# A recommender tower on one core: Gram products in column halves, a twelfth looked-up table, one-hots made from ids that a DMA spreads

## The chip, the cores and the metric

The kernel runs on one core of a Trainium2 chip. The metric is the device time of one execution in microseconds (us); lower is better. Engines are named as the profile names them: PE (TensorE; its weight loads stand apart as PEld), DVE (VectorE), ACT (ScalarE), POOL (GpSimd) and SP (SyncE, which here only starts DMA transfers).

## The reference

For a batch of 512, 27 embedding tables give one vector of 128 numbers each (tables of 1,000, 1,250, 12,500 and 125,000 rows). All 351 pairs of the 27 vectors are multiplied, 16 dense numbers are put behind them, and three layers follow:

```python
e = jnp.stack([tbl_0[ids[:, 0]], ..., tbl_26[ids[:, 26]]], axis=1)        # (512, 27, 128)
dot = jnp.einsum('bnd,bmd->bnm', e, e)
z = dot.reshape(512, 27 * 27)[:, idx]                                       # pairs i < j: (512, 351)
h = jnp.concatenate([z, dense_ctx], axis=1)                                 # (512, 367)
h = jnp.maximum(h @ W_top1 + b_top1, 0.0)                                   # (512, 512)
h = jnp.maximum(h @ W_top2 + b_top2, 0.0)                                   # (512, 256)
y = h @ W_top3                                                              # (512, 1)
```

Everything is float32.

## The kernel before

The batch is cut into four tiles of 128 rows. Vectors reach `embT` (vector element on partitions; batch row and table along the free axis) in two ways.

**Gathered tables (16).** POOL fetches 128 rows of a table by an indirect DMA (64 of them, L376). PE transposes groups of four tables (`transposes`, L382), DVE and ACT copy the groups to `embT` in turn (L546; group numbers that are even go to DVE, odd ones to ACT).

**Looked-up tables (11, of 8 or 10 chunks of 125 rows).** The whole table is loaded (L316 and L317, a ring of three buffers, the next load waits until the oldest table's `lo` is made). ACT rounds it to `hi` (L659), DVE makes `lo = table - hi` (L588). The ids of the table lie in one row; PE spreads that row over all partitions by a matmul (`spread_ids`, L399), ACT adds the partition's offset while it copies it out of PSUM to `idrel` (L651; for the first table DVE does, L570), and DVE compares `idrel` with the chunk's number to make a chunk's one-hot matrix (L582); the last chunk's is made by ACT (L666, L669). PE multiplies each chunk's `hi` and then `lo` by its one-hot (L417, L423) and sums them in PSUM; ACT copies the result to `embT` (L637). One-hots, `hi`, `lo` and the sums have two buffers each. The third, fourth, sixth, eighth, ninth and tenth look-up have a group of transposes ahead of them (`AT_LOOKUP`).

**Second stage.** It follows a list written by hand (`STEPS`, L224 to L237) which PE, DVE and ACT all run through. For a tile: `gram` (L446), where one matmul multiplies four batch rows' 27 vectors with themselves at once (122 x 104 outputs, of which the four blocks on the diagonal are used), in four units of eight matmuls; DVE copies the blocks of two of the four rows to `pairs` and ACT the other two (L539, eight copies each for a unit); SP then moves parts of `pairs` to other partitions by four DMAs (L346) and loads the dense numbers (L325); `h1`, `h2` and `y` are the layers (L461, L485, L496). `h1` takes first a slot that was not moved, then waits for the moved rows. The gram of the first tile waits for the memset of `embT`'s padding on DVE (L597), which stands behind DVE's last look-up work.

A float32 matmul is two records of the profile on PE (two passes), a transpose one, and a product of the look-ups (fp32r) one.

Of the kernel before, what the change touches and what calls it, by code (L numbers as in the profile page):

```python
# [76 lines left out]
def build_tower(nc, ids, ids_looked_up, dense_ctx_t, tables, W1, b1, W2, b2, W3, out):  # L77
# [39 lines left out]
    WARM = 3  # L117
# [9 lines left out]

    with ExitStack() as ctx:
# [59 lines left out]
        id_rows_loaded = sem("id_rows_loaded")  # L188
        id_rows_zeroed = sem("id_rows_zeroed")
        id_rows_ready = sem("id_rows_ready")  # L190
        pick_ready = sem("pick_ready")
        ids_spread = sem("ids_spread")
# [28 lines left out]
        def tr(t, groups):
            return [("transposes", t, g) for g in groups if (t, g) in ORDER[len(AT_LOOKUP):]]

        STEPS = tr(1, [2]) + [("gram", 0, 0)] + tr(1, [3]) + [("gram", 0, n) for n in range(1, UNITS)]  # L224
        for t in range(1, TILES - 1):
            STEPS += [("gram", t, 0)] + [("y", t - 2, None)] * (t >= 2) + [("gram", t, 1)] + tr(t + 1, [0])
            STEPS += [("gram", t, 2)] + tr(t + 1, [1]) + [("gram", t, 3), ("h1", t - 1, None)]
            if t + 1 < TILES - 1:
                STEPS += tr(t + 1, [2, 3]) + [("h2", t - 1, None)]
            else:  # L230
                STEPS += tr(t + 1, [2]) + [("h2", t - 1, None)] + tr(t + 1, [3]) + [("y", t - 1, None)]
        t = TILES - 1
        STEPS += [("gram", t, u) for u in range(UNITS)]


        STEPS += [("h1", t - 1, None), ("h1 unmoved slot", t, None), ("h2", t - 1, None), ("h1", t, None),
                  ("y", t - 1, None), ("h2", t, None), ("y", t, None)]  # L237
# [30 lines left out]
        SPARE = 2  # L268
        Y_AT = 3 * P + WIDTH

        def unit_buffer(t, n):

            if n == SPARE:
                return 2 if t < LAST else 3
            return (t + (0, 1, None, 0)[n]) % 2

        def unit_ps(t, n):

            if n == SPARE:
                return (acc[:, :, :].rearrange("p b (g c) -> p (b g) c", c=P) if t < LAST  # L280
                        else tr_ps[:, :, :, :].rearrange("p b g c -> p (b g) c"))
            return gram_ps[:, unit_buffer(t, n), :, :]

        def copied_units(t, n):

            for u in reversed(range(UNITS * t + n)):
                if unit_buffer(u // UNITS, u % UNITS) == unit_buffer(t, n):
                    return u + 1
            return 0
# [17 lines left out]
        def _(sp):  # L307
            def load_table(k):
                f, r = LOOKED_UP[k], k % RING
                if k >= RING:  # L310
# [432 lines left out]
```

## Time and profile before

| | us |
|---|---|
| median of 3 runs (lowest, highest) | 117.89 (117.34, 118.39) |
| span of the profiled execution, first to last instruction | 115.4 |
| what lies around it (median less span) | 2.5 |
| start of the first gram matmul in the span | 56.7 |
| PE busy | 108.6 (94%) |
| DVE, ACT, POOL busy | 83.7, 76.4, 67.8 |

The profiled execution has no time of its own beside its span, so the median stands for it. The page gives busy time by engine, the span in 40 slices, the DMA queues and the chain of work that ended last; the trace behind it answers with groups of instructions by line, waits, stretches and a timeline. In a timeline row several instructions of one group are merged: start, time from the first's start to the last's end, how many, and in brackets how long the engine stood idle before it and what ended that.

### The profile page before, as it was taken

How to read it: one execution, taken by the hardware profiler on the slowest of the kernel's cores; microseconds unless marked ns; L12 is line 12 of the kernel's file. 1: busy time of each engine (PE TensorE's matmuls, PEld its weight loads, DVE VectorE, ACT ScalarE, POOL GpSimd, SP SyncE). 2: the span in 40 equal slices, each digit the busy share in tenths (PEclk: the TensorE clock that was granted, in tenths of full speed). 3: DMA queues.
4: the chain of work that ended last, by engine and by line, in shares of the span. 5: the costliest groups of instructions: out<-in, count | busy, mean ns of one | idle time of the engine just before them, and what ended most of it. 6: DMA issues, size and time to landing. Idle time of an engine off the chain costs nothing.

```text
span 115.4 us, 2207 instructions
## 1 busy us (share of the span) xinstructions
PE 108.6 (94%) x729; PEld 96.9 (84%) x729; DVE 83.7 (73%) x287; ACT 76.4 (66%) x208; POOL 67.8 (59%) x72
## 2 busy tenths in 40 slices
PE   5599999999989999999799999999999989999991
PEld 4377886888768888887699899999999989999891
DVE  4699699996999996998858989542895416962121
ACT  5456997789958989984369977822778127971210
POOL 2777777777777777787777777776776000000000
PEclk9999999999999999999999999999999999999999
DMA  2898774886548769930221222221221100001000
GB/s 62 252 290 214 165 204 83 230 216 155 129 124 173 196 162 298 351 101 23 77 45 45 71 62 58 64 71 50 60 60 45 40 9 3 0 0 21 0 6 1
DMA packets 5661, 12.16 MB, mean 105 GB/s; under 512 B 2251, under 2 KB 2987, under 8 KB 5522
## 3 DMA queue, kind: packets, MB, share of 16 engines
q1 hardware_dynamic: 3580, 7.80, 25.0%
q0 software_dynamic: 2048, 4.20, 14.5%
q8 instruction: 6, 0.10, 0.4%
q14 instruction: 5, 0.04, 0.1%
q10 hardware_dynamic: 22, 0.02, 0.1%
HBM read 11.77 MB, written 0.00 MB: 102 GB/s over the span
## 4 chain that ended last, share of the span: by engine, by line
PE 70%; DVE 13%; DMA 6%; ACT 5%; issue 2%; SPq 2%
PE gram_ps L446 15%; PE acc L423 14%; PE acc L461 10%; PE acc L417 10%; DMA table<-in_tbl 6%; DVE onehot L582 5%; PE tr_ps L390 5%; PE acc L485 5%; DVE pairs L539 4%; PE gram_ps L461 3%; PE acc L446 3%; DVE lo L588 3%; ACT embT L637 2%; PE tr_ps L485 2%; PE tr_ps L446 1%
## 5 line engine op out<-in xcount | busy, mean ns | idle before, releaser
L376 POOL DMA_INDIRECT emb<-in_tbl,ids_sb x64 | 67.0, 1047 | 20.5 <-issue 19.2
L582 DVE TENSOR_SCALAR onehot<-idrel 125x512 fp32r<-125x512 f32 x81 | 29.1, 429 | 2.9 <-ACT idrel L651 2.8
L417 PE MATMUL acc<-onehot,hi 125*128 125x512 f32 x92 | 25.1, 419 | 1.0 <-DVE onehot L582 1.0
L539 DVE COPY pairs<-gram_ps 26x48 f32<-26x48 f32 (+1 forms) x96 | 19.5, 204 | 8.4 <-PE gram_ps L446 7.1
L539 ACT COPY pairs<-gram_ps 26x48 f32<-26x48 f32 (+1 forms) x96 | 18.7, 194 | 8.5 <-PE gram_ps L446 7.4
L423 PE MATMUL acc<-onehot,lo 125*128 125x512 f32 x92 | 23.4, 397 | 0.6 <-DVE lo L588 0.6
L446 PE MATMUL gram_ps<-embT 128*122 128x104 f32 x192 | 22.3, 270 | 1.2 <-ACT embT L637 0.7
L446 PEld LDWEIGHTS gram_ps<-embT 128*122 128x122 f32 x192 | 21.3, 187 | 1.7 <-ACT embT L637 0.9
L417 PEld LDWEIGHTS acc<-onehot,hi 125*128 125x128 f32 x92 | 17.7, 199 | 5.4 <-ACT hi L659 2.1
L423 PEld LDWEIGHTS acc<-onehot,lo 125*128 125x128 f32 x92 | 17.4, 191 | 5.4 <-DVE lo L588 1.8
L637 ACT COPY embT<-acc 128x512 f32<-128x512 f32 (+2 forms) x12 | 12.3, 1041 | 6.8 <-PE acc L423 6.8
L588 DVE TENSOR_TENSOR lo<-table,hi 125x256 fp32r<-125x256 f32 x46 | 16.3, 412 | 0.0
L659 ACT CAST hi<-table 125x1024 fp32r<-125x1024 f32 (+2 forms) x13 | 12.3, 949 | 3.7 <-DMA table<-in_tbl 3.7
L461 PE MATMUL acc<-pairs,w_sb 128*128 128x128 f32 x96 | 11.4, 277 | 0.0
L461 PEld LDWEIGHTS acc<-pairs,w_sb 128*128 128x128 f32 x96 | 10.9, 192 | 0.2
L390 PE MATMUL tr_ps<-ident,emb 128*128 128x128 f32 x64 | 9.4, 272 | 0.0
L390 PEld LDWEIGHTS tr_ps<-ident,emb 128*128 128x128 f32 x64 | 7.7, 142 | 0.9
L666 ACT ACTIVATE near<-idrel,chunk 125x512 f32<-125x512 f32 x11 | 8.0, 730 | 0.0
L669 ACT ACTIVATE onehot<-near 125x512 fp32r<-125x512 f32 x11 | 7.0, 633 | 0.3
L546 ACT COPY embT<-tr_ps 128x512 f32<-128x512 f32 x8 | 4.9, 610 | 3.0 <-PE tr_ps L390 2.9
L651 ACT ACTIVATE idrel<-gram_ps,base_f 125x512 f32<-125x512 f32 x10 | 6.8, 682 | 0.0
L614 DVE TENSOR_SCALAR h1T<-acc,b_sb 128x128 f32<-128x128 f32 x6 | 1.8, 347 | 5.9 <-PE acc L461 5.9
(51 smaller groups left out, 84.2 us busy)
## 6 DMA issues: line engine op xcount, KB each, us to landing
table<-in_tbl SPq DMA_DIRECT2D x8, 480.0 KB
table<-in_tbl SPq DMA_DIRECT2D x2, 600.0 KB
emb<-in_tbl,ids_sb POOLq DMA_INDIRECT x64, 3.5
w_sb<-in_W SPq DMA_DIRECT2D x1, 1024.0 KB
w_sb<-in_W SPq DMA_DIRECT2D x1, 512.0 KB, 8.9
table<-in_tbl SPq DMA_DIRECT2D x2, 240.0 KB
pairs<-pairs SPq DMA_DIRECT2D x16, 15.0 KB
table<-in_tbl SPq DMA_DIRECT2D x8, 20.0 KB
```

The costliest lines, as they stand in the source:

```text
L376: pool.indirect_dma_start(emb[:, t % EMB_RING, gathered_features.index(f), :], None, tables[f], bass.IndirectOffsetOnAxis(ids_sb[:, t, f:f ...
L390: last = nc.tensor.transpose(tr_ps[:, n % 2, k, :], emb[:, t % EMB_RING, first + k, :], ident[:, :])
L417: nc.tensor.matmul(acc[:, b, 0:batch], hi[0:ROWS_K, b, c, :], one_hot(k, c), start=(c == 0), stop=False)
L423: last = nc.tensor.matmul(acc[:, b, 0:batch], lo[0:ROWS_K, b, c, :], one_hot(k, c), start=False, stop=(c == CHS[k] - 1))
L446: last = nc.tensor.matmul(unit_ps(t, n)[0:ROWS, g, 0:WIDTH], vectors[:, QUAD * p0:QUAD * p0 + ROWS], embT[:, t, p0:p0 + SG, 1:FEATS], star ...
L461: last = nc.tensor.matmul(h1_ps(t, n), w1_sb[:, a, P * n:P * (n + 1)], pairs[:, t % 2, a + MOVED_SLOTS, :], start=(a == UNMOVED), stop=(a ...
L485: last = nc.tensor.matmul(h2_ps(t, m), w2_sb[:, c, P * m:P * (m + 1)], h1T[:, t % 2, c, :], start=(c == 0), stop=(c == H1C - 1))
L539: last = copy(pairs[QUAD * q:QUAD * q + FEATS - 1, t % 2, a:SLOTS, c0:c0 + UNITG], src.rearrange("r g a -> r a g"))
L582: nc.vector.tensor_scalar(one_hot(k, c), idrel[0:ROWS_K, b, 0:batch], float(c), None, ALU.is_equal).then_inc(onehot_by_dve, 1)
L588: last = nc.vector.tensor_tensor(lo[0:ROWS_K, b, two, :], table[0:ROWS_K, r, two, :], hi[0:ROWS_K, b, two, :], ALU.subtract)
L637: nc.scalar.copy(embT[:, tiles, :, LOOKED_UP[k]], src[:, tiles, :]).then_inc(vectors_out, 1)
L659: nc.scalar.copy(hi[0:ROWS_K, b, c, :], table[0:ROWS_K, r, c, :]).then_inc(hi_ready, 1)
```

## The change

Five parts:

- **Look-ups.** Table 9 (1,250 rows, 10 chunks) is looked up and no longer gathered: 12 look-ups, 15 gathered tables, 60 gathers. The groups of transposes have 4, 4, 4 and 3 tables, and eight of the sixteen stand between the look-ups.
- **Ids.** `spread_ids` and `idrel` are gone. A DMA reads a table's row of 512 ids for all 128 partitions (`load_ids`, 256 KB written), from SP's queue ahead of each table, for the first table from ACT's queue. DVE's one-hot takes those int32 ids, adds the partition's offset from an operand of one number per partition and compares with the chunk's number, in one instruction. ACT's `near` reads the ids too.
- **Look-up order on PE.** A `lo` matmul waits for its own two chunks of `lo`, not for the whole table's.
- **Gram.** A matmul covers two batch rows (58 x 52 outputs); two of them, written to PSUM partitions from 0 and from 64, take the place of one. The built program gives them tiles of 64 array columns, at column 0 and at column 64. A unit is 16 groups of four rows (32 matmuls), two units a tile, one PSUM buffer each; a copy moves 96 or 112 elements per partition and not 48 or 56, and there are half as many.
- **Order and ends.** `STEPS` is another list, ten warm-up matmuls stand ahead in place of three, `y` of the first three tiles is computed at once with `w3` as the weights, and the result is stored by two DMAs.

```diff
-LOOKED_UP_TABLES = [4, 6, 3, 7, 8, 5, 11, 12, 15, 20, 21]
+LOOKED_UP_TABLES = [4, 6, 3, 7, 8, 5, 11, 12, 9, 15, 20, 21]
-    WARM = 3
+    WARM = 10
-    UNITG = 8
-    WIDTH = SG * (FEATS - 1)
-    ROWS = QUAD * (SG - 1) + FEATS - 1
+    HALF = SG // 2
+    UNITG = 16
+    WIDTH = HALF * (FEATS - 1)
+    ROWS = QUAD * (HALF - 1) + FEATS - 1
...
-        AT_LOOKUP = {2: ORDER[0], 3: ORDER[1], 5: ORDER[2], 7: ORDER[3], 8: ORDER[4], 9: ORDER[5]}
+        AT_LOOKUP = {2: ORDER[0], 3: ORDER[1], 5: ORDER[2], 6: ORDER[3], 7: ORDER[4], 8: ORDER[5], 10: ORDER[6],
+                     11: ORDER[7]}
+        STEPS = [("gram", 0, 0), ("gram", 0, 1), ("transposes", 2, 0), ("gram", 1, 0), ("gram", 1, 1),
+                 ("transposes", 2, 1), ("h1", 0, None), ("transposes", 2, 2), ("h2", 0, None), ("transposes", 2, 3),
+                 ("h1", 1, None), ("gram", 2, 0), ("transposes", 3, 0), ("gram", 2, 1), ("h2", 1, None),
+                 ("transposes", 3, 1), ("transposes", 3, 2), ("h1", 2, None), ("transposes", 3, 3),
+                 ("gram", 3, 0), ("gram", 3, 1), ("h2", 2, None), ("h1 unmoved slot", 3, None), ("y", 2, None),
+                 ("h1", 3, None), ("h2", 3, None), ("y", 3, None)]
...
+            def load_ids(k):
+                if k >= RING:
+                    sp.wait_ge(near_ready, k - RING + 1)
+                    sp.wait_ge(onehot_by_dve, sum(DVE_CHS[:k - RING + 1]))
+                sp.dma_start(ids_all[:, k % RING, :],
+                             ids_looked_up[k:k + 1, :].broadcast_to([P, batch])).then_inc(ids_all_loaded[k % RING], 16)
...
-                    sp.wait_ge(lo_ready, parts_to(k - RING + 1))
+                    sp.wait_ge(lo_ready, pieces_to(k - RING + 1))
...
             for k in range(RING, NK):
+                load_ids(k)
                 load_table(k)
...
-            def spread_ids(k):
-                nc.tensor.matmul(spread_ps(k), pick[:, k:k + 1].broadcast_to([P, P]), id_rows_r[:, :],
-                                 start=True, stop=True).then_inc(ids_spread, 1)
...
-                    for n, part in enumerate(parts(k)):
-                        if c == part.start:
-                            pe.wait_ge(lo_ready, parts_to(k) + n + 1)
+                    if c % 2 == 0:
+                        pe.wait_ge(lo_ready, pieces_to(k) + c // 2 + 1)
...
                 for g in range(UNITG):
-                    p0 = SG * (UNITG * n + g)
-                    last = nc.tensor.matmul(unit_ps(t, n)[0:ROWS, g, 0:WIDTH], vectors[:, QUAD * p0:QUAD * p0 + ROWS],
-                                            embT[:, t, p0:p0 + SG, 1:FEATS], start=True, stop=True)
+                    for h in range(2):
+                        p0 = SG * (UNITG * n + g) + HALF * h
+                        last = nc.tensor.matmul(unit_ps(t, n)[P // 2 * h:P // 2 * h + ROWS, g, 0:WIDTH],
+                                                vectors[:, QUAD * p0:QUAD * p0 + ROWS],
+                                                embT[:, t, p0:p0 + HALF, 1:FEATS], start=True, stop=True)
...
+                if 0 < t < LAST:
+                    pe.wait_ge(relu2_by_act, t)
+                    pe.wait_ge(relu2_by_dve, t)
...
-                if k == 0:
-                    dve.wait_ge(first_idrel_ready, 1)
-                else:
-                    dve.wait_ge(idrel_ready, k)
+                dve.wait_ge(ids_all_loaded[r], 16 * (k // RING + 1))
...
-                    nc.vector.tensor_scalar(one_hot(k, c), idrel[0:ROWS_K, b, 0:batch], float(c), None,
-                                            ALU.is_equal).then_inc(onehot_by_dve, 1)
+                    nc.vector.tensor_scalar(one_hot(k, c), ids_all[0:ROWS_K, r, :], base_f[0:ROWS_K, own(k)], float(c),
+                                            ALU.add, ALU.is_equal).then_inc(onehot_by_dve, 1)
...
-                if k >= 1:
-                    act.wait_ge(ids_spread, k + 1)
-                    nc.scalar.activation(idrel[0:ROWS_K, b, 0:batch], spread_ps(k)[0:ROWS_K, :],
-                                         ACT.Identity, bias=base_f[0:ROWS_K, own(k)]).then_inc(idrel_ready, 1)
```

Where the rows stand now. Names: `onehot`, `lo`, `hi` as above; `table` and `ids_all` are what SP loads; `gram_ps`, `acc` and `tr_ps` are PSUM; `w_sb` are the layers' weights.

SP's queue at the start, before:

```order
L319 DMA ids_sb<-in_ids 128x108
L316 DMA table<-in_tbl 120x512
L317 DMA table<-in_tbl 5x512
L316 DMA table<-in_tbl 120x512
L317 DMA table<-in_tbl 5x512
L316 DMA table<-in_tbl 120x1024
L317 DMA table<-in_tbl 5x1024
```

and now:

```order
L301 DMA ids_sb<-in_ids 128x108
L298 DMA table<-in_tbl 120x512
L299 DMA table<-in_tbl 5x512
L298 DMA table<-in_tbl 120x512
L299 DMA table<-in_tbl 5x512
L287 DMA ids_all<-in_ids_looked_up 128x512
L298 DMA table<-in_tbl 120x1024
L299 DMA table<-in_tbl 5x1024
```

The second table (the 120x1024) stands behind an id load of 128 x 512 numbers; the first table's id load is on ACT's queue.

DVE from the last look-up to the first gram copies, before:

```order
L582 TENSOR_SCALAR onehot<-idrel 125x512 x7
L588 TENSOR_TENSOR lo<-table,hi 125x256 x4
L595 MEMSET pairs 128x2x128
L596 MEMSET pairs 128x2x128
L597 MEMSET embT 128x512x5
L546 COPY embT<-tr_ps 128x128x4
```

and now:

```order
L545 TENSOR_SCALAR onehot<-ids_all,base_f 125x512 x7
L551 TENSOR_TENSOR lo<-table,hi 125x256 x4
L519 COPY embT<-tr_ps 128x128x4
L558 MEMSET pairs 128x2x128
L559 MEMSET pairs 128x2x128
L560 MEMSET embT 128x512x5
```

A copy of transposes now stands between the last `lo` and the memsets that the first gram waits for.

PE around the layers of the third tile and the gram of the fourth, before:

```order
L446 MATMUL gram_ps<-embT 122x104 x16
L446 MATMUL tr_ps<-embT 122x104 x8
L446 MATMUL gram_ps<-embT 122x104 x8
L461 MATMUL acc<-pairs,w_sb 128x128 x16
L461 MATMUL gram_ps<-pairs,w_sb 128x128 x4
L485 MATMUL tr_ps<-h1T,w_sb 128x128 x8
L461 MATMUL gram_ps<-pairs,w_sb 128x128 x12
```

and now:

```order
L425 MATMUL gram_ps<-embT 58x52 x32
L464 MATMUL acc<-h1T,w_sb 128x128 x8
L378 MATMUL tr_ps<-ident,emb 128x128 x8
L444 MATMUL acc<-pairs,w_sb 128x128 x16
L378 MATMUL tr_ps<-ident,emb 128x128 x3
L425 MATMUL gram_ps<-embT 58x52 x64
L464 MATMUL tr_ps<-h1T,w_sb 128x128 x8
L444 MATMUL gram_ps<-pairs,w_sb 128x128 x4
L474 MATMUL tr_ps<-h2T,w_sb 1x128 x6
L444 MATMUL gram_ps<-pairs,w_sb 128x128 x12
```

Before, the whole gram of the fourth tile stood between the third tile's gram and its `h1`; now the `h1` of the third tile follows that tile's own gram with an `h2` and eight transposes between. Ahead of the fourth tile's moved rows (the x12) stood 16 + 4 + 8 matmuls of two records; now 8 + 4 + 6.

## Rows read from the trace of the kernel before

**Rows 1.** Busy time of each engine by stretch: its length, busy us, clock, DMA share, GB/s.
```profile
core 0: us, PE busy (x) PEld busy (x) DVE busy (x) ACT busy (x) POOL busy (x), PEclk, DMA share, GB/s
4.76:13.36 8.60, 8.03 (x27) 6.29 (x28) 7.67 (x23) 6.52 (x12) 6.77 (x7) 1.00 0.87 235
13.36:53.40 40.04, 39.45 (x184) 31.88 (x182) 38.14 (x109) 35.18 (x47) 31.50 (x29) 1.00 0.68 180
66.10:112.60 46.50, 46.04 (x414) 45.62 (x414) 25.51 (x112) 24.97 (x113) 17.59 (x19) 1.00 0.14 35
```

**Rows 2.** Groups of instructions by line and shape: busy us, mean ns, idle before.
```profile
L582 DVE TENSOR_SCALAR onehot<-idrel 125x512 fp32r<-125x512 f32 x81 | 29.1, 429 | 2.9 <-ACT idrel L651 2.8
L567 DVE CAST id_rows_r<-id_rows 11x512 fp32r<-11x512 int32 x1 | 0.4, 415 | 0.7 <-DMA id_rows<-in_ids_looked_up 0.7
L570 DVE TENSOR_SCALAR idrel<-gram_ps,base_f 125x512 f32<-125x512 f32 x1 | 0.8, 752 | 1.0 <-PE gram_ps L399 1.0
L546 DVE COPY embT<-tr_ps 128x512 f32<-128x512 f32 x8 | 5.4, 675 | 0.1
L446 PE MATMUL gram_ps<-embT 128*122 128x104 f32 x192 | 22.3, 270 | 1.2 <-ACT embT L637 0.7 <-issue 0.3 <-DVE pairs L539 0.2
L461 PE MATMUL acc<-pairs,w_sb 128*128 128x128 f32 x96 | 11.4, 277 | 0.0
L539 DVE COPY pairs<-gram_ps 26x56 f32<-26x56 f32 x48 | 10.0, 209 | 0.7
L539 DVE COPY pairs<-gram_ps 26x48 f32<-26x48 f32 x48 | 9.5, 198 | 7.7 <-PE gram_ps L446 7.1
```

**Rows 3.** Timeline of the first look-ups (start us, us, engine, line, what).
```profile
9.58 0.62 ACT L659 CAST hi<-table 125x512 fp32r<-125x512 f32 x1 [1.50 <-DMA table<-in_tbl]
13.36 3.22 DVE L582 TENSOR_SCALAR onehot<-idrel 125x512 fp32r<-125x512 f32 x9 [0.93 <-ACT idrel L651]
16.50 1.75 DVE L588 TENSOR_TENSOR lo<-table,hi 125x256 fp32r<-125x256 f32 x5
```

**Rows 4.** Timeline around the last look-up and the first gram.
```profile
49.75 1.98 PE L423 MATMUL acc<-onehot,lo 125*128 125x512 f32 x8
51.97 1.42 DVE L588 TENSOR_TENSOR lo<-table,hi 125x256 fp32r<-125x256 f32 x4
54.42 2.19 DVE L597 MEMSET embT<- 128x2560 f32 x1 [0.48 <-issue]
56.69 1.78 PEld L446 LDWEIGHTS gram_ps<-embT 128*122 128x122 f32 x16 [0.90 <-ACT embT L637]
```

**Rows 5.** Timeline of the second stage, PE alone.
```profile
82.39 0.60 PE L390 MATMUL tr_ps<-ident,emb 128*128 128x128 f32 x4
82.83 1.85 PE L446 MATMUL acc<-embT 128*122 128x104 f32 x16
80.24 0.52 PE L496 MATMUL acc<-w_sb,h2T 128*128 128x1 f32 x4
100.83 3.75 PE L461 MATMUL acc<-pairs,w_sb 128*128 128x128 f32 x32
107.39 2.92 PE L461 MATMUL gram_ps<-pairs,w_sb 128*128 128x128 f32 x24
```

**Rows 6.** Timeline of the second stage: moves of rows, and the end.
```profile
66.07 3.47 SPq L346 DMA_DIRECT2D pairs<-pairs  x4
70.95 0.63 SPq L325 DMA_DIRECT2D pairs<-in_ctx_t  x2
74.18 3.01 SPq L346 DMA_DIRECT2D pairs<-pairs  x4
78.46 0.65 SPq L325 DMA_DIRECT2D pairs<-in_ctx_t  x2
101.24 1.72 DVE L539 COPY pairs<-gram_ps 26x48 f32<-26x48 f32 x8
110.51 2.03 PE L485 MATMUL acc<-h1T,w_sb 128*128 128x128 f32 x16
113.41 0.16 DVE L623 COPY y_sb<-gram_ps 128x2 f32<-128x2 f32 x1 [0.47 <-PE gram_ps L496]
```

More of the change, by code:

```diff
@@ L187, in build_tower @@
         onehot_by_act = sem("onehot_by_act")
[L188 to L192, printed above, removed]
+        ids_all_loaded = [sem(f"ids_all_loaded{r}") for r in range(RING)]
         hi_ready = sem("hi_ready")
@@ L218, in build_tower @@
         ORDER = [(t, g) for t in range(TILES) for g in range(NFG)]
-        AT_LOOKUP = {2: ORDER[0], 3: ORDER[1], 5: ORDER[2], 7: ORDER[3], 8: ORDER[4], 9: ORDER[5]}
[L221 to L229, printed above, removed]
-            else:
[L231 to L237, printed above, removed]
+        AT_LOOKUP = {2: ORDER[0], 3: ORDER[1], 5: ORDER[2], 6: ORDER[3], 7: ORDER[4], 8: ORDER[5], 10: ORDER[6],
+                     11: ORDER[7]}
+        assert TILES == 4 and len(AT_LOOKUP) == 2 * NFG
+        STEPS = [("gram", 0, 0), ("gram", 0, 1), ("transposes", 2, 0), ("gram", 1, 0), ("gram", 1, 1),
[4 more added lines that the diff above has]
+                 ("h1", 3, None), ("h2", 3, None), ("y", 3, None)]
         MOVES = QUADS
@@ L267, in build_tower @@
         LAST = TILES - 1
[L268 to L275, printed above, removed]
         def unit_ps(t, n):
[L279 to L282, printed above, removed]
+            return gram_ps[:, n, :, :]
         def copied_units(t, n):
[L286 to L289, printed above, removed]
+            return max(UNITS * (t - 1) + n + 1, 0)
         def h1_ps(t, n):
-            return acc[:, n // 2, P * (n % 2):P * (n % 2 + 1)] if t < LAST else gram_ps[:, n // 2, 4 * (n % 2), :]
+            return (acc[:, n // 2, P * (n % 2):P * (n % 2 + 1)] if t < LAST
+                    else gram_ps[:, n // 2, 8 * (n % 2):8 * (n % 2) + 2, :]
+                    .rearrange("p g c -> p (g c)"))
         def h2_ps(t, m):
@@ L319, in _ @@
             sp.dma_start(ids_sb[:, :, :], ids.rearrange("(p t) f -> p t f", t=TILES)).then_inc(ids_loaded, 16)
-            for k in range(RING):
+            load_table(0)
+            for k in range(1, RING):
+                load_ids(k)
                 load_table(k)
@@ L331, in _ @@
             for k in range(RING, NK):
+                load_ids(k)
                 load_table(k)
@@ L431, in gram @@
                     pe.wait_ge(pads_zeroed, 1)
-                if t == 0 and n == SPARE:
+                if t == 1 and n == 0:
                     pe.wait_ge(vectors_out, NK + 1)
@@ L528, in _ @@
                 elif kind == "y":
-                    y(t)
+                    y(range(LAST) if t < LAST else [t])
         def move_pairs(copy, t, n, s):
@@ L660, in _ @@
                     if n == 0:
-                        if k == 0:
-                            act.wait_ge(first_idrel_ready, 1)
-                        else:
-                            act.wait_ge(idrel_ready, k)
-                        nc.scalar.activation(near[0:ROWS_K, 0:batch], idrel[0:ROWS_K, b, 0:batch], ACT.Square,
-                                             bias=chunk[0:ROWS_K, own(k)]).then_inc(near_ready, 1)
+                        act.wait_ge(ids_all_loaded[r], 16 * (k // RING + 1))
+                        if k >= 1:
+                            act.wait_ge(onehot_by_act, k)
+                        nc.scalar.activation(near[0:ROWS_K, :], ids_all[0:ROWS_K, r, :], ACT.Square,
+                                             bias=base_near[0:ROWS_K, own(k)]).then_inc(near_ready, 1)
                 act.wait_ge(near_ready, k + 1)
@@ L712 @@
     tiles = ids.shape[0] // P
-    by_group = ids.reshape(QUADS, P // QUADS, tiles, -1).transpose(1, 0, 2, 3).reshape(P, tiles, -1)
+    by_group = ids.reshape(tiles, QUADS, P // QUADS, -1).transpose(2, 1, 0, 3).reshape(P, tiles, -1)
     places = [(PLACES[i], PLACES[j]) for j in range(len(PLACES)) for i in range(j)]
@@ L719 @@
         "ids_looked_up": by_group[:, :, LOOKED_UP].transpose(2, 1, 0).reshape(-1, ids.shape[0]),
-        "ctx_t": ctx.reshape(P, tiles, -1).transpose(2, 1, 0),
+        "ctx_t": ctx.reshape(tiles, P, -1).transpose(2, 0, 1),
         "W1": laid_w1(inputs["W_top1"], pair_rows),
```

98 lines of the change are left out of this document (40 added, 58 removed).

## The prediction

> **What bounds the kernel now.** I read the stretches first. From 13.4 to 53.4 us, the look-ups, three engines are all but full: PE 39.5 of 40.0, DVE 38.1, ACT 35.2 [rows 1]. So this stretch is worth what the longest of three nearly equal queues is worth. In the 8.6 us ahead of it the DMA engines are busy to 87% at 235 GB/s [rows 1], and ACT waits 1.50 us for a table [rows 3]: there the loads set the pace. From 66.1 to 112.6 PE is busy 46.0 of 46.5 while DVE and ACT idle nearly half [rows 1]: the second stage is PE's sum, and nothing else.
>
> Then the spacing of instructions, which counts where an engine is full. It is a timeline row's length less one duration, over the count less one. One-hots: nine in 3.22 us with 0.42 each, 0.35 apart; `lo`: five in 1.75, 0.335 apart [rows 3]. On PE: look-up products 0.226 [rows 4]; transposes 0.11, gram passes 0.105 (16 in 1.85, 0.27 each), `h1` passes 0.112, `y` passes about 0.095 [rows 2, 5].
>
> **The front, to the first gram (56.7 us now).** Five terms.
>
> Ids by DMA: a load writes 256 KB. The first two share the stream with the second table, the one ACT waits for. 0.52 MB at 235 GB/s is 2.2 us. The third table's one-hots, at 13.36 today, then start 2.2 us later, less the 0.93 that they wait for `idrel` today [rows 3]: +1.3. Ends: -0.9 (the loads find room) and +2.4 (all three early loads, 3.3 us, ahead of that table). Later loads run beside a DMA share of 0.68 [rows 1]; two ring places give each some 6 us, and I put them at nothing.
>
> The two other waits of DVE for `idrel`, 2.8 in all less the 0.93 [rows 2, 3]: -1.9. ACT's `idrel`, PE's `spread_ids` and the finer `lo` waits free those engines, not DVE; I give nothing for that, since DVE is then the longest: 90 one-hots x 0.35 + 51 `lo` x 0.335 + 4 copies x 0.68 = 51.3 us, against PE's 204 x 0.226 + 30 x 0.11 = 49.4.
>
> The twelfth table, ten chunks, on DVE: 9 x 0.35 + 5 x 0.335 = +4.8.
>
> The one-hot with int32 ids and an operand per partition is not in this trace. A cast of 512 int32 numbers takes 415 ns, no more than a one-hot, so the type should cost nothing. The operand: the only like pair is the PSUM add at 752 against the PSUM copy at 675 [rows 2], 77 ns. From the third table on there are 76 such one-hots: 0 to +5.9. I take 0, by the row of the same shape, because 0.06 to 0.07 of each one-hot already lies under its neighbour and would hide most of it.
>
> DVE's last `lo` ends at 53.4 and the gram starts at 56.69: between them stand the memsets, the last from 54.42 to 56.61 [rows 4]. (The row names ACT; `pads_zeroed` ends as late.) A copy of transposes now stands ahead of the memsets: 0.68 [rows 2], +0.7. So PE's earlier end of the last look-up buys nothing, and PE idles some 3 us there; the granted clock is 1.00 throughout today [rows 1], and if it fell, the first unit would take twice its 2.2.
>
> Sum: +1.3 - 1.9 + 4.8 + 0 + 0.7 = **+4.9**, the gram at 61.6.
>
> **The second stage (58.7 us from gram to end now).** PE's work: 256 gram passes x 0.105 = 26.9, 40 transposes x 0.11 = 4.4, `h1` and `h2` 4 x (32 + 16) passes x 0.112 = 21.5, `y` 16 x 0.095 = 1.5.
>
> The gram becomes 512 passes, half as wide both ways. If a pass costs by its width and they run in turn, 0.053; if the two halves run side by side on their own columns, 0.026; if a pass has a price of its own, up to 0.105. No row shows two tiles at once. The built program gives the halves separate columns of the array, and a pass here is dearer by its columns than by its number (one column 0.095 with 128 weight columns, 128 columns 0.112), so I take 0.035, side by side with a quarter lost: 17.9, a gain of 9.0. Ten transposes fewer: -1.1.
>
> The price is in the waits, because PE no longer has other gram work to put between a tile's gram and its `h1`. After a tile's last unit come that unit's copies: eight of 96 or 112 elements. At the 11 ns for 8 elements between 198 and 209 [rows 2] they are 264 to 286 ns, 2.2 a unit. Then SP starts four moves and the rows land: 66.07 to 70.95, 74.18 to 78.46, and copies' end at 102.96 to PE's start at 107.39 [rows 5, 6]: 4.9, 4.3, 4.4. I take 4.4. So the rows come 6.7 us after a tile's gram ends. Counted from the first gram, with units of 2.24 us:
>
> - First tile: gram ends 4.5, rows 11.2; PE does a transpose group, the second tile's gram and another group, to 9.9, and the unmoved slot: waits 1.1. `h1` ends 14.6.
> - Second tile: gram ends 9.4; SP first reloads dense numbers, so rows land at 17.5; PE gets there at 17.4: 0.1.
> - Third tile: units end 23.1 and 25.8; copies end 28.3 (the transposes' copy stands between), rows 32.7; PE has only `h2` (1.8) and two groups and stands ready at 28.7: waits **4.0**. `h1` ends 36.0.
> - Fourth tile: 0.6 for the copy of the last transposes; gram to 41.5, copies to 43.8, rows 48.2. PE has `h2`, the unmoved slot (waiting 0.5) and `y`, to 45.8: waits **2.4**. Then 24 passes, `h2`, `y`.
>
> PE: 17.9 + 3.3 + 21.5 + 1.5 = 44.2, waits 8.7, last relu and `y` 0.9 as now (112.54 to 113.41), result out 2.0 as now (113.41 to 115.4) [rows 6]: 55.8, -2.9. Then the change of tile shape, thirteen times between gram, `y` and the rest. A pass alone lasts 0.277 where passes follow at 0.112 [rows 2, 5], so emptying the array is 0.165 at most, 2.1 in all; 0 if it costs nothing. Most falls into waits: I take +0.7. Sum **-2.2**.
>
> The Trainium skill (TensorEngine Tiling, Tiling Modes, Key Properties) says that a change of tiling mode drains the array while different tiles work in parallel; no run shown yet has either. By the first statement alone the stage would be 1.4 longer than I took, by the second alone 2.5 shorter; both lie inside the range of my case below.
>
> **Sum.** +4.9 - 2.2 = +2.7. The sum is against the profiled span of 115.4 and the 2.5 around it, that is the median of 117.89; 117.89 + 2.7 = **120.6**.
>
> **Rivals.**
>
> *The halves run in turn* (0.053). For it: no row shows overlap, passes start one after another. Against: separate columns. Gram 27 as now, waits still 3.9 and 2.4: the stage +5.5, in all 128.3. Chance 0.20.
>
> *The moved rows are not waited for*: faster. The place is `h1` of the first, third and fourth tile. If rows land 3.0 us or less after the copies and not 4.4, over 3.7 us of the waits go (1.0 + 1.4 + 1.4), and that decides; without any wait of these three it is 7.5 less, 113.1. For it: starting the moves is 3.0 to 3.5 of the 4.3 to 4.9 [rows 6], so the transfers themselves are short. Against: three intervals, none under 4.3. Chance 0.10.
>
> *The one-hot falls to a slower rate.* 752 against 429 ns [rows 2] x 90 = +29, near 150. The int32 cast speaks against it. Chance 0.05.
>
> *Narrower passes are not shorter* (0.105 each): the gram doubles, +27 over the first rival, about 155. Then the change does not do what it says. Chance 0.04.
>
> **How the numbers follow.** My case has 0.61. Its own range: front from 2.2 lower to 2.4 higher (1.1 ids, 1.3 if the operand costs 0.017 beyond the overlap), gram from 0.026 (2 lower) to 0.045 (3 higher), tile changes 0.7 lower to 1.4 higher; not all ends at once: 116 to 125. With the first rival the range is 115.5 to 130, leaving out 0.19. About 1% (1.2 us) is what a measurement of this kernel can tell from no change. Of my 0.61, 0.06 lie below 116.7, 0.20 between 116.7 and 119.1, 0.35 above. With 0.10 faster and 0.29 slower from the rivals: 0.16, 0.20, 0.64.
>
> **What would show it.** First gram near 61.6, DVE full from some 15 us to 57 with one-hots 0.35 apart; ACT's `hi` of the second table begun at about 11.8. A gram unit (64 passes) in 2.2 us, not 1.7 or 3.4. PE idle some 4 us ahead of `h1` of the third tile and 2.4 ahead of the fourth's moved slots. Wrong are: a first gram before 59, one-hots over 0.37 apart, rows that land within 3 us of the copies, or units of 3 us and more.

## The result, and the profile after

The changed kernel takes **133.57 us** (median of four, 131.45 to 138.23); the kernel before took 117.88 beside it. Their ratio is **1.122, 95% interval 1.113 to 1.130**. The forecast was 120.6 with a range to 130. The profiled execution took 134.17 (span 132.4) and is one of the two slower of the four, which the ratio leaves out.

By stage (us):

| | before | forecast | after |
|---|---|---|---|
| start of the first gram | 56.7 | 61.6 | 73.2 |
| from there to the end of the span | 58.7 | 56.5 | 59.2 |

So 11.6 of the miss lie ahead of the first gram and 2.7 behind it. Busy time of the engines by stretch, as [rows 1], in the changed kernel; the last two stretches are the matmuls of `h1` for the third and fourth tile:

```profile
core 0: us, PE busy (x) PEld busy (x) DVE busy (x) ACT busy (x) POOL busy (x), PEclk, DMA share, GB/s
4.76:13.36 8.60, 6.73 (x25) 5.10 (x24) 8.14 (x22) 5.17 (x9) 6.49 (x5) 0.80 1.02 247
13.36:69.30 55.94, 46.68 (x208) 37.38 (x207) 46.89 (x124) 35.40 (x45) 47.40 (x29) 0.94 0.71 193
73.23:130.50 57.27, 46.30 (x750) 43.08 (x750) 22.94 (x80) 21.68 (x81) 23.30 (x25) 0.94 0.14 37
105.89:110.97 5.08, 5.08 (x30) 5.08 (x31) 0.00 (x0) 0.62 (x2) 0.00 (x0) 0.66 0.00 0
123.34:127.70 4.36, 4.36 (x24) 4.36 (x25) 0.35 (x1) 0.73 (x2) 0.00 (x0) 0.61 0.02 4
```

In the look-ups PE, DVE and ACT were all but full before [rows 1]. Now each idles 9 us or more of 55.9 and **POOL** is the busiest, 47.4 us for 29 gathers. Also new is a granted clock under 1.00 (PEclk, as a share of full speed).

The groups of instructions (busy us, mean ns, idle before), as [rows 2]:

```profile
L364 POOL DMA_INDIRECT emb<-in_tbl,ids_sb x60 | 80.2, 1337 | 22.0 <-issue 18.0 <-DMA ids_sb<-in_ids 4.0
L545 DVE TENSOR_SCALAR onehot<-ids_all,base_f 125x512 fp32r<-125x512 int32 x90 | 36.9, 479 | 12.8 <-PE acc L401 8.9 <-DMA ids_all<-in_ids_looked_up 3.8
L378 PE MATMUL tr_ps<-ident,emb 128*128 128x128 f32 x60 | 10.0, 289 | 9.7 <-DMA emb<-in_tbl,ids_sb 9.7
L512 DVE COPY pairs<-gram_ps 26x112 f32<-26x112 f32 x32 | 8.6, 268 | 0.4
```

A gather takes 1337 ns in the mean (before: 67.0 us for 64, 1047 ns). PE waits 9.7 us for gathered rows at the transposes, where it had waited for none, and behind PE the look-ups stop: DVE's one-hots wait 8.9 us for PE to free a buffer. POOL's and DVE's timeline at the start of this, and later:

```profile
5.65 1.11 POOL L364 DMA_INDIRECT emb<-in_tbl,ids_sb  x1 [4.02 <-DMA ids_sb<-in_ids]
12.31 5.00 POOL L364 DMA_INDIRECT emb<-in_tbl,ids_sb  x1 [0.31 <-issue]
13.54 3.65 DVE L545 TENSOR_SCALAR onehot<-ids_all,base_f 125x512 fp32r<-125x512 int32 x9
17.62 4.15 POOL L364 DMA_INDIRECT emb<-in_tbl,ids_sb  x1 [0.30 <-issue]
18.78 2.86 DVE L545 TENSOR_SCALAR onehot<-ids_all,base_f 125x512 fp32r<-125x512 int32 x7
30.29 0.94 POOL L364 DMA_INDIRECT emb<-in_tbl,ids_sb  x1 [0.31 <-issue]
63.88 4.21 POOL L364 DMA_INDIRECT emb<-in_tbl,ids_sb  x1 [0.30 <-issue]
65.12 2.85 DVE L545 TENSOR_SCALAR onehot<-ids_all,base_f 125x512 fp32r<-125x512 int32 x7
```

Three gathers last over 4 us. Each was under way when a row of one-hots began and ends 0.12 or 0.13 us after that row's last one: 17.31 after 17.19, 21.77 after 21.64, 68.09 after 67.97. While DVE idles (30.29) a gather takes 0.94. Those that start inside a row take 0.94 to 1.3 or are held to its end too. PE in the same execution, with the waits that matter:

```profile
30.08 1.12 PE L378 MATMUL tr_ps<-ident,emb 128*128 128x128 f32 x4 [6.47 <-DMA emb<-in_tbl,ids_sb]
73.23 3.62 PE L425 MATMUL gram_ps<-embT 128*58 128x52 f32 x128 [1.99 <-ACT embT L600]
84.36 3.62 PE L444 MATMUL acc<-pairs,w_sb 128*128 128x128 f32 x30 [2.05 <-DMA pairs<-pairs]
94.47 1.92 PE L425 MATMUL gram_ps<-embT 128*58 128x52 f32 x64
105.89 5.24 PE L444 MATMUL acc<-pairs,w_sb 128*128 128x128 f32 x30 [3.31 <-DMA pairs<-pairs]
118.50 1.16 PE L444 MATMUL gram_ps<-pairs,w_sb 128*128 128x128 f32 x8 [0.82 <-DVE pairs L512]
123.34 4.54 PE L444 MATMUL gram_ps<-pairs,w_sb 128*128 128x128 f32 x24 [3.14 <-DMA pairs<-pairs]
```

Behind the wait of 6.47 us the granted clock is 0.58 in the mean from 30.0 to 36.0 us, so that a part of the look-ups runs slower as well.

A unit of 64 passes takes 1.92 us: (1.92 - 0.22)/63 = **0.027 a pass**, a quarter of the 0.105 before [rows 5]. This is the figure for halves side by side (0.026), and not the one for halves in turn (0.053). The overlap itself was not measured: passes in turn, each cheaper by both of its widths, would also give a quarter. The Trainium skill (TensorEngine Tiling (Array Packing), Tiling Modes, Key Properties) says that different tiles can work in parallel; the 0.027 fits that. The same 30 passes of `h1` take 3.62 us for the first tile and 5.24 for the third: behind a wait of 3.31 us the granted clock is 0.66 in the mean, so that for a part of this stretch it stands at the lower of its two levels (1.2 and 2.4 GHz).

### The profile page after: what moved, and what is told of

It reads as the page before. It is cut to its first block, busy times and chain, and to the rows that moved or that the text cites. A ratio compares the mean times of both kernels' runs of the same rounds, so it can differ in the third digit from the quotient of the medians.

```text
span 132.4 us, 2659 instructions
## 1 busy us (share of the span) xinstructions
PE 105.4 (80%) x1004; PEld 90.6 (68%) x1004; DVE 82.1 (62%) x234; ACT 64.8 (49%) x138; POOL 81.0 (61%) x68
## 4 chain that ended last, share of the span: by engine, by line
POOL 35%; PE 24%; DMA 13%; DVE 11%; issue 10%; SPq 5%; ACT 1%; DVEq 0%
POOL emb L364 35%; PE acc L444 10%; DVE pairs L512 9%; SPq L331 5%; DMA emb<-in_tbl,ids_sb 5%; DMA pairs<-pairs 5%; PE gram_ps L425 4%; DMA ids_sb<-in_ids 4%; PE gram_ps L444 3%; PE acc L464 3%; PE acc L396 1%; PE acc L401 1%; PE tr_ps L378 1%; ACT embT L600 1%; DVE h2T L582 1%
## 5 line engine op out<-in xcount | busy, mean ns | idle before, releaser
L364 POOL DMA_INDIRECT emb<-in_tbl,ids_sb x60 | 80.2, 1337 | 22.0 <-issue 18.0
L545 DVE TENSOR_SCALAR onehot<-ids_all,base_f 125x512 fp32r<-125x512 int32 x90 | 36.9, 479 | 12.8 <-PE acc L401 8.9
L396 PE MATMUL acc<-onehot,hi 125*128 125x512 f32 x102 | 29.1, 432 | 1.9 <-DVE onehot L545 1.9
L512 DVE COPY pairs<-gram_ps 26x96 f32<-26x96 f32 (+1 forms) x64 | 16.5, 258 | 6.4 <-PE gram_ps L425 5.5
L512 ACT COPY pairs<-gram_ps 26x96 f32<-26x96 f32 (+1 forms) x64 | 15.2, 238 | 9.6 <-PE gram_ps L425 8.9
L425 PE MATMUL gram_ps<-embT 128*58 128x52 f32 x512 | 14.9, 217 | 2.8 <-ACT embT L600 2.0
L425 PEld LDWEIGHTS gram_ps<-embT 128*58 128x58 f32 x512 | 14.2, 133 | 4.1 <-ACT embT L600 2.4
L378 PEld LDWEIGHTS tr_ps<-ident,emb 128*128 128x128 f32 x60 | 7.2, 146 | 12.0 <-DMA emb<-in_tbl,ids_sb 11.2
L444 PE MATMUL gram_ps<-pairs,w_sb 128*128 128x128 f32 x32 | 5.7, 353 | 4.0 <-DMA pairs<-pairs 3.1
L625 ACT ACTIVATE near<-ids_all,base_near 125x512 f32<-125x512 int32 x12 | 8.7, 726 | 0.0
L444 PEld LDWEIGHTS gram_ps<-pairs,w_sb 128*128 128x128 f32 x32 | 5.3, 262 | 4.4 <-issue 3.4
```

What stands on the lines that cost most here:

```text
L364: pool.indirect_dma_start(emb[:, t % EMB_RING, gathered_features.index(f), :], None, tables[f], bass.IndirectOffsetOnAxis(ids_sb[:, t, f:f ...
L378: last = nc.tensor.transpose(tr_ps[:, n % 2, k, :], emb[:, t % EMB_RING, first + k, :], ident[:, :])
L396: nc.tensor.matmul(acc[:, b, 0:batch], hi[0:ROWS_K, b, c, :], one_hot(k, c), start=(c == 0), stop=False)
L425: last = nc.tensor.matmul(unit_ps(t, n)[P // 2 * h:P // 2 * h + ROWS, g, 0:WIDTH], vectors[:, QUAD * p0:QUAD * p0 + ROWS], embT[:, t, p0:p ...
L444: last = nc.tensor.matmul(h1_ps(t, n), w1_sb[:, a, P * n:P * (n + 1)], pairs[:, t % 2, a + MOVED_SLOTS, :], start=(a == UNMOVED), stop=(a ...
L512: last = copy(pairs[QUAD * q:QUAD * q + FEATS - 1, t % 2, a:SLOTS, c0:c0 + UNITG], src.rearrange("r g a -> r a g"))
```

## The experiments

Two theories stood at first: that the id loads' traffic crowds the DMA engines and so the gathers, and, as rival 1, that the new form of one-hot on DVE holds POOL. Rival 2 was the earlier place of the transposes.

**e1: no id loads.** POOL fills `ids_all` once and `load_ids` does nothing; DVE's one-hots keep their form.

```diff
-                sp.dma_start(ids_all[:, k % RING, :],
-                             ids_looked_up[k:k + 1, :].broadcast_to([P, batch])).then_inc(...)
...
+            nc.gpsimd.memset(ids_all[:, :, :], 7).then_inc(ids_all_loaded[0], 1)
```

> The changed kernel without any load of the looked-up ids: POOL fills the id tile with one constant instead, so the one-hots are those of a wrong id; every instruction of DVE, ACT and PE stays. Theory (the broadcast id loads, 12 x 256 KB, crowd the DMA engines, so the feature ids land late, POOL's gathers take several us each, and PE waits in order at the transposes): POOL's first gather begins near 3 us, not 5.65; no gather between 10 and 25 us lasts 4 us; PE's wait for gathered rows ahead of the sixth look-up goes; the first gram is at 60 to 64 us, not 73.2, and the whole about 10 us shorter, near 122. Rival 1 (DVE's longer one-hot with int32 and an operand holds POOL): one-hots are as before, so gathers stay long, PE still waits 6 us or more, first gram at 71 or later. Rival 2 (only the earlier place of the transposes): PE waits as before, first gram at 70 or later.

Measured: 130.52 (123.41 to 134.09). Groups and the first gram:

```profile
L364 POOL DMA_INDIRECT emb<-in_tbl,ids_sb x60 | 76.7, 1278 | 18.2 <-issue 18.2
70.85 3.62 PE L425 MATMUL gram_ps<-embT 128*58 128x52 f32 x128 [0.62 <-ACT embT L600]
```

The first gather began at 3.12, as the theory said, but gathers stayed at 1278 ns, PE's wait of 5.9 us merely came at another look-up, and the gram began at 70.85. In this execution no more than 2.4 of the 11.6 us are the loads'. But the four executions differ widely, and the fastest, which left no trace, took 123.41: 8.0 us less than the changed kernel's fastest, and near the theory's 122. So e1's trace speaks against my theory and does not settle it. e5 below shows that such a loss needs no loads, and e3 that the loads alone do not make it; what they add beside the operand stays open.

**e2: only the first three id loads.**

```diff
             for k in range(RING, NK):
-                load_ids(k)
                 load_table(k)
...
```

> The changed kernel with only the first three id loads; the later tables read an earlier table's ids, so their one-hots are of wrong ids. Theory: the early burst is still there, so the first gather begins late (about 5.6) and the gathers near 12 and 18 us stay long, but those after 25 us take about 1 us, and the last is out some us earlier; PE's wait ahead of the sixth look-up stays for the most part; first gram at 66 to 72. If it is the later nine loads that cost: 64 or less. Rival 1 (the one-hot's form holds POOL): 73, nothing changes.

Measured in one execution: 135.3, gathers at 1276 ns, first gram at 71.0. This by itself lies where the theory had it too; beside e1's trace it says that gathers are as long with three loads as with none.

**e3: the one-hot without its operand.**

```diff
-nc.vector.tensor_scalar(one_hot(k, c), ids_all[0:ROWS_K, r, :], base_f[0:ROWS_K, own(k)], float(c),
-                        ALU.add, ALU.is_equal)
+nc.vector.tensor_scalar(one_hot(k, c), ids_all[0:ROWS_K, r, :], float(c), None, ALU.is_equal)
```

> The changed kernel with DVE's one-hot as one comparison with a constant, without the operand per partition (the one-hots are wrong in place; their count and shape stay). Theory: one-hots come down from 0.396 us start to start to 0.35 (if the operand is what lengthens them; if the int32 ids do, they stay at 0.39), while gathers stay as long and PE waits as long ahead of the sixth look-up: first gram at 70 to 73. Rival 1 (the one-hot's form holds POOL): gathers fall to 1.05 us in the mean, first gram near 60.

Measured in one execution: **123.1**. Groups, and the first gram:

```profile
L364 POOL DMA_INDIRECT emb<-in_tbl,ids_sb x60 | 61.8, 1030 | 21.8 <-issue 17.7 <-DMA ids_sb<-in_ids 3.9 <-PE tr_ps L378 0.3
L545 DVE TENSOR_SCALAR onehot<-ids_all 125x512 fp32r<-125x512 int32 x90 | 32.6, 431 | 4.5 <-DMA ids_all<-in_ids_looked_up 3.6 <-PE acc L401 0.7
62.01 3.62 PE L425 MATMUL gram_ps<-embT 128*58 128x52 f32 x128 [0.46 <-ACT embT L600]
```

All id loads are there, the DMA engines are busy to 0.96 from 13 to 61 us, and no gather is over 1.32 us. The first gram begins 11.2 us earlier. Rival 1 holds: it is the one-hot. Rival 2 falls with it as the main cause, since the transposes stand where the change put them; 2.4 us of PE's waits for gathered rows are left.

**e4: the kernel before, with the id loads added** into a tile that nothing reads.

```diff
...
             for k in range(RING, NK):
+                load_ids(k)
                 load_table(k)
```

The first three loads are added too, where the change has them.

> The kernel before with the twelve broadcast id loads added, in the places that the change gives them, into a tile that nothing reads. Nothing else differs. Theory: the feature ids land late (first gather at 5 us or later, not 2.97), gathers of 4 to 5 us appear, and PE waits for gathered rows: the first gram comes 3 to 9 us after 56.7, the whole at 121 to 127. Rival 1 and rival 2 (one-hot form, place of the transposes): neither is in this kernel, so 118 as before, within 1 us.

Measured: 122.44 against 117.37, ratio 1.045 (1.038 to 1.051). The time is in my theory's range and its mechanism is not there: gathers take 1015 ns, and POOL waits 1.4 us for the ids of the first, as before (1.3). ACT waits for the tables, 12.0 us in place of 3.7, and DVE for ACT's `idrel`:

```profile
L676 ACT CAST hi<-table 125x1024 fp32r<-125x1024 f32 (+2 forms) x13 | 12.3, 949 | 12.0 <-DMA table<-in_tbl 12.0
L597 DVE TENSOR_SCALAR onehot<-idrel 125x512 fp32r<-125x512 f32 x81 | 29.2, 429 | 5.6 <-ACT idrel L668 5.6
61.29 1.92 PE L461 MATMUL gram_ps<-embT 128*122 128x104 f32 x16 [0.71 <-ACT embT L652]
```

So 3 MB more do cost, 4.6 us to the first gram, by these waits where DVE hangs on ACT's `idrel`. In e3, where it does not, ACT waits 9.4 for tables and it costs nothing that shows (62.0 against 61.9 of e9 below, which has no loads).

What of the one-hot is it? It has an operand, two operations and int32 ids. **e5** gives the one-hots of the kernel before a column of zeros as operand, with the addition that it needs; **e6** to **e8** take one of the three from the changed kernel.

```diff
 e5 -nc.vector.tensor_scalar(one_hot(k, c), idrel[...], float(c), None, ALU.is_equal)
    +nc.vector.tensor_scalar(one_hot(k, c), idrel[...], zero_f[0:ROWS_K, :], float(c), ALU.add, ALU.is_equal)
 e6 +nc.vector.tensor_scalar(one_hot(k, c), ids_all[...], base_f[0:ROWS_K, own(k)], None, ALU.is_equal)
 e7 +nc.vector.tensor_scalar(one_hot(k, c), ids_all[...], -500.0, float(c), ALU.add, ALU.is_equal)
 e8 +nc.vector.tensor_scalar(one_hot(k, c), ids_all[...].bitcast(F32), base_f[0:ROWS_K, own(k)], float(c), ...)
```

> The kernel before with one edit: DVE's one-hots add an operand per partition (a column of zeros in SBUF) ahead of the comparison, as the changed kernel's do; float32 data, no id loads, the second stage as before. Theory A (the operand read from SBUF is what lengthens the one-hot and what holds POOL's gathers): one-hots 0.39 to 0.40 us start to start instead of 0.35, gathers of 2 to 5 us while they run, mean 1.2 us or more instead of 1.05, PE waits for gathered rows; 121 to 131 in all. Theory B (it takes int32 ids): gathers 1.05 in the mean, one-hots 0.35 apart, 118 as before. Theory C (two operations in one instruction instead of one): as theory A here.

> The changed kernel with DVE's one-hot as one comparison of the int32 ids with the operand per partition, no second operation and no constant (the one-hots are wrong in place). Theory A (the operand): one-hots stay at 0.39 apart, gathers of 2 to 5 us stay, mean near 1.3, first gram at 68 or later. Theory C (two operations in one instruction): gathers near 1.03 in the mean, first gram near 62.

> The changed kernel with DVE's one-hot as two operations with two constants, no operand from SBUF (the one-hots are wrong in place); int32 ids. Theory A (the operand): one-hots at 0.35 apart, gathers 1.03 in the mean, none over 1.5, first gram near 62, in all near 123. Theory C (two operations): gathers of 2 to 5 us, first gram at 68 or later.

> The changed kernel with the same bits of the ids read as float32 instead of int32 in DVE's one-hot, operand and both operations kept (the one-hots are wrong in place). Theory A (the operand): as the changed kernel, gathers 1.3 in the mean, first gram at 68 or later. Theory B (int32 ids): gathers near 1.03, one-hots at 0.35, first gram near 62.

| | operand | operations | ids | mean gather ns | longest us | first gram | whole us |
|---|---|---|---|---|---|---|---|
| before | no | 1 | f32 | 1047 | 2.62 | 56.7 | 117.9 |
| e5 | yes | 2 | f32 | 1256 | 4.60 | 63.6 | 132.09 |
| changed | yes | 2 | int32 | 1337 | 5.00 | 73.2 | 133.57 |
| e6 | yes | 1 | int32 | 1294 | 3.84 | 69.5 | 132.01 |
| e8 | yes | 2 | f32 | 1236 | 2.56 | 70.0 | 132.58 |
| e7 | no | 2 | int32 | 1023 | 1.25 | 63.8 | 124.87 |
| e3 | no | 1 | int32 | 1030 | 1.32 | 62.0 | 123.1 |

(e3 and e6 to e8 ran once each; e5 is the median of five.) By mean gather and first gram the operand divides the list and nothing else does; theories B and C fall. The gathers of all profiles say the same: beside one-hots with the operand 82 of 364 took 1.4 us or more (six kernels), beside one-hots without it 2 of 492 (eight kernels). Both of these are in the kernel before, and the longer one was held in the same way, to 0.12 us behind the end of a row (52.17 after 52.05):

```profile
49.55 2.62 POOL L376 DMA_INDIRECT emb<-in_tbl,ids_sb  x1 [0.30 <-issue]
49.63 2.42 DVE L582 TENSOR_SCALAR onehot<-idrel 125x512 fp32r<-125x512 f32 x7
```

So one-hots with a constant can hold a gather as well; they did so once. The operand makes it common.

In e5 the **operand**, with no other part of the change, makes the kernel before slower by 1.125 (1.117 to 1.134); its 132.09 lies just above the 121 to 131 expected. This is as much as the whole change, but the two figures agree by chance, as the loss lies elsewhere: 6.9 us ahead of the first gram, and 6.3 behind it, where PE waits 0.8, 1.5 and 1.9 us for late gathers and the next 32 gram passes take 5.22 us in place of 3.58. POOL, DVE and PE in e5:

```profile
L586 DVE TENSOR_SCALAR onehot<-idrel,zero_f 125x512 fp32r<-125x512 f32 x81 | 33.2, 484 | 4.8 <-ACT idrel L655 4.7
L392 PE MATMUL tr_ps<-ident,emb 128*128 128x128 f32 x64 | 10.3, 286 | 9.3 <-DMA emb<-in_tbl,ids_sb 9.3
17.41 3.85 POOL L378 DMA_INDIRECT emb<-in_tbl,ids_sb  x1 [0.30 <-issue]
18.27 2.87 DVE L586 TENSOR_SCALAR onehot<-idrel,zero_f 125x512 fp32r<-125x512 f32 x7
63.63 1.95 PE L448 MATMUL gram_ps<-embT 128*122 128x104 f32 x16
```

Again the gather ends 0.12 us after the row of one-hots (21.26 after 21.14). The Trainium skill (SBUF — State Buffer, SBUF: two separate sides and A bandwidth-pool intuition that's wrong) tells of a port pair that DVE and GpSimd share as an exclusive lock, by which a DMA started from GpSimd waits until DVE is done, plus some 115 ns. The 0.12 to 0.13 us agree, though here they count from the end of a whole row of instructions. The Trainium skill (SBUF — State Buffer, Who interferes with whom) names `tensor_scalar` among the instructions that can contend with GpSimd; here the operand decides how often, as gathers take 1.01 to 1.05 us in the mean beside the same instruction with a constant. No run shows the port itself, and why the operand does this, and why only some gathers are held, stays open.

**e9: the ids' path of before** in the changed kernel (look-ups and second stage as changed), and **e10: ids by DMA, the base added by ACT**. Both make one-hots without an operand.

```diff
 e9  +                spread_ids(k + 2)           # PE, and ACT's idrel from PSUM; no load_ids
 e10 +                nc.scalar.activation(idrel[0:ROWS_K, b, 0:batch], ids_all[0:ROWS_K, r, :],
     +                                     ACT.Identity, bias=base_f[0:ROWS_K, own(k)]).then_inc(idrel_ready, 1)
 both +nc.vector.tensor_scalar(one_hot(k, c), idrel[0:ROWS_K, b, 0:batch], float(c), None, ALU.is_equal)
```

> The changed kernel with the ids' path of before put back: PE spreads the id rows, ACT makes idrel, DVE's one-hots compare it with a constant; no id loads, twelve look-ups and the new second stage kept. Theory (the operand was the loss in front; the new second stage is no gain as it stands): one-hots 0.35 apart, gathers near 1.05, no wait of PE for gathered rows over 1 us; first gram at 61 to 62.5 (56.7 of before, 4.8 for the twelfth table, 0.7 for a copy), second stage 59 to 60 as in the changed kernel, in all 122 to 124.5: slower than before. Rival (the second stage suffers from the disturbed front): second stage 56.5 or less, in all under 120.

> The changed kernel with ids still loaded to all partitions by DMA, but ACT adds the base once a table (12 more instructions on ACT, about 0.7 us each) and DVE's one-hots compare with a constant, without an operand. Theory: as without the operand: gathers near 1.03, one-hots 0.35 apart, first gram at 62 to 64, in all 122 to 126. Rival (ACT's added 8 us make it the longest queue): first gram at 66 or later.

Measured: 123.17, ratio 1.047 (1.040 to 1.054), and 125.82, ratio 1.070 (1.060 to 1.079). PE in e9:

```profile
61.87 3.62 PE L433 MATMUL gram_ps<-embT 128*58 128x52 f32 x128 [1.63 <-ACT embT L624]
94.22 6.15 PE L452 MATMUL acc<-pairs,w_sb 128*128 128x128 f32 x30 [3.42 <-DMA pairs<-pairs]
```

With an undisturbed front (61.9) the second stage is 121.1 - 61.9 = 59.2, as in the changed kernel, so that its 2.7 over the forecast are its own and not the disturbed front's. In e10 the first gram is at 63.4, with DVE waiting 7.2 us for ACT.

**e11: e9 with another order of the second stage**, and **e12: the same with eleven look-ups**. The next tile's gram goes between a tile's gram and its `h1`.

```diff
-... ("gram", 1, 1), ("transposes", 2, 1), ("h1", 0), ..., ("h1", 1), ("gram", 2, 0), ..., ("gram", 2, 1),
-    ("h2", 1), ..., ("h1", 2), ("transposes", 3, 3), ("gram", 3, 0), ("gram", 3, 1), ("h2", 2), ...
+... ("gram", 1, 1), ("transposes", 2, 1), ("transposes", 2, 2), ("h1", 0), ("transposes", 2, 3), ("h2", 0),
+    ("gram", 2, 0), ("gram", 2, 1), ("h1", 1), ("transposes", 3, 0), ("h2", 1), ("transposes", 3, 1), ...,
+    ("transposes", 3, 3), ("gram", 3, 0), ("gram", 3, 1), ("h1", 2), ("h2", 2), ...
```

> The kernel with the ids' path of before, twelve look-ups and the new second stage, with PE's second stage in another order: the next tile's gram is put between a tile's gram and its h1, as before the change. Theory (the column halves do save 9 us of PE, and the waits for moved rows with the clock that they cost take it back): waits ahead of h1 of the third and fourth tile under 1 us, granted clock 1.00 in the second stage, first gram at 61 to 62.5, second stage 48 to 52, in all 111 to 116. Rival (the copies of DVE and ACT, 2.2 us a unit, or POOL's last gathers hold PE whatever the order): second stage 56 or more, 119 or more in all.

> The same with eleven look-ups instead of twelve, that is the front of before with the second stage of the change in the new order. Theory: first gram at 56.5 to 57.5 as before, the later gathers (64, the last after some 85 us) hold the last tile's transposes a little; second stage 49 to 54, in all 107 to 113. Rival (the gathers set the end): as late as with twelve look-ups, 111 to 116, since 4 more gathers of 1.25 us come ahead of the last tile's gram.

Measured: e11 **110.09, ratio 0.938 (0.931 to 0.945)**, faster than both kernels and a little faster than expected; e12 111.3, ratio 0.946 (0.940 to 0.952). The second stage of e11 (its stretch, and PE), then a row of e12's PE:

```profile
60.97:106.00 45.03, 42.29 (x750) 39.73 (x750) 23.00 (x80) 21.68 (x81) 16.03 (x17) 1.00 0.13 34
60.97 3.62 PE L433 MATMUL gram_ps<-embT 128*58 128x52 f32 x128 [1.63 <-ACT embT L624]
71.82 3.62 PE L452 MATMUL acc<-pairs,w_sb 128*128 128x128 f32 x30 [1.34 <-DMA pairs<-pairs]
93.02 3.84 PE L452 MATMUL acc<-pairs,w_sb 128*128 128x128 f32 x32
100.38 2.94 PE L452 MATMUL gram_ps<-pairs,w_sb 128*128 128x128 f32 x24
```

```profile
88.41 1.08 PE L378 MATMUL tr_ps<-ident,emb 128*128 128x128 f32 x4 [4.23 <-DMA emb<-in_tbl,ids_sb]
```

The stage is 46.8 us, 12.4 less than in e9. Of the waits for moved rows 1.34 is left (e9: 1.78, 3.42, 2.72), the clock is 1.00, and `h1` takes 3.84 and 2.94 for the third and fourth tile. In e12 the first gram comes 4.0 earlier (56.94), but the last of 64 gathers ends at 86.9, not 82.2 with 60, and PE waits 4.23 for it: by the medians the twelfth look-up is worth 1.2 us here, though the two intervals overlap.

## Why the prediction was wrong

**The step that failed is the operand's.** Its own cost was sized at nothing with an end at +5.9. Nine one-hots in 3.65 us are (3.65 - 0.48)/8 = 0.396 apart, by the same working 0.349 before, so 76 x 0.047 = +3.6: not nothing, but inside the bounds. What neither bound held is what it does to another engine: POOL's gathers went from 1047 to 1337 ns in the mean (1030 without the operand, e3), and PE waited 9.7 us for their rows. I asked what the instruction costs DVE, not who else stands still meanwhile, and no row of before could have priced it, since no one-hot there has an operand; but the gather of 2.62 us at 49.55 could have shown that a row of one-hots can hold POOL. Without it (e3) the first gram is at 62.0 against my 61.6, and the time 123.1 in my range. That the gathers had room is the other half: before, PE waited for none, so I left POOL out of the sum. Without the operand the change is still slower than the kernel before (e9, ratio 1.047); what is left over of the miss there is in the second stage.

The other terms of the front:

- *Ids, +1.3.* The third table's one-hots began at 13.54, +0.2. The first gather came 2.7 us later, and without the operand PE waited 1.8 to 2.5 us for gathered rows (e10, e3, e7); I had counted neither. That later loads cost nothing nearly held without the operand (in e3 DVE waits 3.6 us for the first ids and 1.3 us for all else in the look-ups) and would have failed for the kernel before (e4).
- *Waits for `idrel`, -1.9:* not told apart. e9 has them and e3 has not, with the id loads the other way round, and they begin within 0.2 us.
- *Twelfth table, +4.8:* e12 to e11 4.0, e12 to e9 4.9. Held.
- *Copy ahead of the memsets, +0.7:* it takes 0.67 us there. Held. PE idles 1.99 us ahead of the first gram, where I had some 3.

**The second stage** was forecast at 56.5 and is 59.2. Its calendar from the first gram held to 0.1 us for three tiles: `h1` of the first tile's moved slots at 11.1 (forecast 11.2), of the second at 17.5 (17.4), of the third at 32.7 (32.7). Rows landed 4.4 to 4.9 us after the copies (4.4). The gram was quicker than I took, 0.027 and not 0.035 a pass, and that gained nothing, since the copies (2.15 us a unit) set the pace; that they are so near to my units of 2.24 us, and the calendar with them, is luck. Then the missed term: the clock. `h1` of the third tile takes 5.24 in place of 3.62 and of the fourth 4.54 in place of 2.94, 3.2 us together, behind waits of 3.31 and 3.14. I spoke of a falling clock for the idle time ahead of the first gram and put it at nothing for these waits, which I had forecast myself at 4.0 and 2.4. In e11 the slow stretches are gone with the waits.

**The rivals.** Halves in turn at 0.053 (0.20) and passes no shorter (0.04): refuted by 0.027. My reason against the second was weak: the two passes that I compared (0.095 and 0.112) have 128 weight columns both, so they fit a price per pass as well. Rows not waited for (0.10): refuted, 9.3 us of waits stand there with the one for the unmoved slot. The slower rate of the one-hot (0.05) was right to suspect the operand and wrong in the place: it is POOL that falls to a slower rate.

## What to carry to other kernels

When an instruction changes its form, ask which other engine's work lies beside it in the trace, and try the new form alone in the old kernel: e5, one edit, showed a loss that no row of the old kernel could price. A matmul made cheaper is worth only what stands ready to fill the time it frees; here the second stage with column halves takes 46.8 us in one order and 59.2 in another, against 58.7 in the kernel before, and the waits cost once more through the clock.

## What the runs showed of the hardware

- DVE's `tensor_scalar` with an operand per partition read from SBUF held gathers that POOL had started: a held gather ends 0.12 to 0.13 us after the last of a row of such instructions, up to 5.00 us long and not 0.94. With constants the mean was 1.01 to 1.05 us, at DMA shares of 0.68 (before) and 0.96 (e3) in the look-ups, and one gather was held so (2.62 us, in the kernel before).
- PE waits of 2.7 to 3.4 us ahead of `h1` were followed by granted clocks of 0.55 to 0.66 over the next 4 to 6 us (the changed kernel and e9); shorter ones were not always: 30 passes of `h1` took 3.62 us, their full speed, behind 2.05, and 5.24 behind 1.81 in e10.
- Passes of 58 x 52 float32 products, issued to the two column halves of the array alternately, ran at 0.027 us a pass, a quarter of the 0.105 of a 122 x 104 product.
